# An expert stage over 15 pieces of tokens grouped by expert in place of 32 dense pairs

## The edit

The gate's choices are turned into a place for every (token, choice) in a table of HBM that holds each expert's tokens together. After the second layernorm, each block's rows (128 values and four of bookkeeping) are written to their two places by indirect copies from GpSimd, eight for each block. Once all four blocks are placed, DVE works out a plan of 15 pieces (expert, first row, biases, filled rows; enough for any split of 4096 choices over 8 experts), and the expert stage runs over the pieces. For each, GpSimd issues one indirect copy for the 512 rows, one for the expert's split weights (1 MB, which it stored to HBM during attention), and four that scatter the gated results to HBM. PE turns rows on the way in and results on the way out. At the end both results of each token are read back and added to the residual. The table is filled with zeros at the start by one copy of the ACT queue.

```diff
+N_TILES = (TOPK * T + E * (QB - 1)) // QB
...
+ROW = D + 4
+XG_ROWS = (E + 1) * T
+W_BUFS = 4
...
+        _when = (N_STEPS + k for k in range(1, 17))
...
+                                 "logits", "route", "shares", "top", "choose", "rank")):
...
+        x_sorted = nc.dram_tensor("x_sorted", (XG_ROWS, ROW), F32).ap()
+        w_dram = nc.dram_tensor("w_dram", (E * P, 4 * F), F32).ap()
+        mid_dram = nc.dram_tensor("mid_dram", (T, D), F32).ap()
+        y_dram = nc.dram_tensor("y_dram", (TOPK * T, D), F32).ap()
...
+                    if what == "project":
                         sp.wait_ge(misc_read, MISC_USE[what, a])
+                        sp.dma_start(mid_v[:, TB * a:TB * a + TB, :], x_sb[:, TB * a:TB * a + TB, :]).then_inc(mid_stored, 16)
...
+            sp.wait_ge(mid_stored, 16 * NB)
+            sp.wait_ge(xn2_ready, NB)
+            sp.dma_start(x_sb[:], mid_dram.rearrange("(p i) d -> p i d", i=NT)).then_inc(mid_back, 16)
+            sp.wait_ge(expert_done, N_TILES)
+            for b in range(2):
+                sp.wait_ge(y_sent[b], 16 * TB * ((N_TILES + 1 - b) // 2))
+            for c in range(NB):
+                for k in range(TOPK):
+                    sp.dma_start(y_back[:, k, TB * c:TB * c + TB, :],
+                                 y_dram[T * k:T * k + T, :].rearrange("(p i) d -> p i d", i=NT)[:, TB * c:TB * c + TB, :]
+                                 ).then_inc(y_in[c], 16)
+            for c in range(NB):
+                sp.wait_ge(out_ready, c + 1)
+                sp.dma_start(out.rearrange("a (p i) d -> p (a i) d", i=NT)[:, TB * c:TB * c + TB, :],
+                             x_sb[:, TB * c:TB * c + TB, :]).then_inc(out_stored, 16)
...
+            def send_rows(j):
+
+                pool.wait_ge(slots_ready, j + 1)
+                for k in range(TOPK):
+                    for i in range(TB):
+                        nc.gpsimd.indirect_dma_start(x_sorted, bass.IndirectOffsetOnAxis(slots[:, j, k, i:i + 1].bitcast(U32), 0),
+                                                     xn[:, j % 2, i, :], None).then_inc(rows_sent[j], 16)
...
+            def store_weights(e):
+
+                if e >= 2:
+                    pool.wait_ge(w_stored[e % 2], 16 * (e // 2))
...
+                    hi, lo = (w_split2[:, e % 2, layer, r] for r in range(2))
...
+                pool.wait_ge(w_split, 2 * e + 2)
+                nc.gpsimd.dma_start(w_dram[P * e:P * e + P, :], w_out[:, e % 2, :]).then_inc(w_stored[e % 2], 16)
+
+            pool.wait_ge(sorted_zeroed, 16)
+            send_rows(0)
+            send_rows(1)
+            pool.wait_ge(wt_read, EARLY_W)
+            pool.wait_ge(misc_read, MISC_USE["expert_weights", W_GROUPS - 1])
+            pool.wait_ge(q_ready, NB)
+            for e in range(E):
+                store_weights(e)
+                if e == 3:
+                    send_rows(2)
+            send_rows(3)
+
+            def load_parts(t):
+                if t >= W_BUFS:
+                    pool.wait_ge(expert_done, t - W_BUFS + 1)
+                nc.gpsimd.indirect_dma_start(w_parts[:, t % W_BUFS].rearrange("p l r f -> p (l r f)"), None, w_dram,
+                                             bass.IndirectOffsetOnAxis(w_index[:, t:t + 1].bitcast(U32), 0)
+                                             ).then_inc(parts_in[t % W_BUFS], 16)
+
+            def load_rows(t):
+                if t >= 2:
+                    pool.wait_ge(x_split, t - 1)
+                nc.gpsimd.indirect_dma_start(x_rows[:, t % 2, :], None, x_sorted.rearrange("(r k) c -> r (k c)", k=TB),
+                                             bass.IndirectOffsetOnAxis(x_index[:, t:t + 1].bitcast(U32), 0)
+                                             ).then_inc(rows_in[t % 2], 16)
+
+            def send_y(t):
+                pool.wait_ge(y_gated, t + 1)
+                for i in range(TB):
+                    nc.gpsimd.indirect_dma_start(y_dram, bass.IndirectOffsetOnAxis(goes_to[:, t, i:i + 1].bitcast(U32), 0),
+                                                 y_rows[:, t % 2, i, :], None, bounds_check=TOPK * T - 1,
+                                                 oob_is_err=False).then_inc(y_sent[t % 2], 16)
+
+            pool.wait_ge(w_stored[0], 16 * E // 2)
+            pool.wait_ge(w_stored[1], 16 * E // 2)
+            pool.wait_ge(plan_w, 1)
+            load_parts(0)
+            for b in range(NB):
+                pool.wait_ge(rows_sent[b], 16 * TOPK * TB)
+            pool.wait_ge(plan_x, 1)
+            load_rows(0)
+            load_parts(1)
+            load_rows(1)
+            for m in range(N_TILES + 3):
+                if m + 2 < N_TILES:
+                    load_rows(m + 2)
+                    load_parts(m + 2)
+                if m >= 3:
+                    send_y(m - 3)
...
+            act.wait_ge(zeros_ready, 4)
+            nc.scalar.dma_start(x_sorted.rearrange("(p a) c -> p (a c)", p=P).rearrange("p (a c) -> p a c", c=TB * ROW),
+                                zeros[:].rearrange("p (a c) -> p a c", a=1).to_broadcast([P, XG_ROWS // P // TB, TB * ROW])
+                                ).then_inc(sorted_zeroed, 16)
...
+            act.wait_ge(plan_b1, 1)
+            for m in range(N_TILES + 2):
+                if m >= 2:
+                    act.wait_ge(expert_done, m - 1)
+                    if m >= 4:
+                        act.wait_ge(y_turned, m - 3)
+                    nc.scalar.activation(yT[:, m % 2, :], pv[:], ACT.Identity, bias=b2_of[:, m - 2:m - 1]).then_inc(y_copied, 1)
...
+                if what == "choose":
+
+                    wide4 = [P, TB, E]
...
+                    step(nc.vector.tensor_tensor(picked[:], chosen[:, 0], chosen[:, 1], ALU.add))
...
+                if what == "rank":
+
+                    rank_ps = misc[:, 0:TB * E].rearrange("p (i e) -> p i e", e=E)
+                    if a == NB - 1:
+                        nc.vector.tensor_copy(count[:], misc[:, TB * E:TB * E + E])
+                    nc.vector.tensor_tensor(place_f[:], rank_ps, ebase[:].rearrange("p (a e) -> p a e", a=1)
+                                            .to_broadcast([P, TB, E]), ALU.add).then_inc(misc_read, 1)
+                    dve.wait_ge(misc_read, MISC_USE[what, a])
+                    step(nc.vector.tensor_tensor(place_k[:], chosen[:], place_f[:].rearrange("p (k i) e -> p k i e", k=1)
+                                                 .to_broadcast([P, TOPK, TB, E]), ALU.mult))
+                    step(nc.vector.tensor_reduce(slot_f[:], place_k[:], AX_X, ALU.add))
...
+            def plan():
...
+            def split_rows(t):
+
+                dve.wait_ge(x_turned, t + 1)
+                nc.vector.tensor_copy(x_parts[:, t % 2, 0], misc[:]).then_inc(x_rounded, 1)
+                dve.wait_ge(x_rounded, t + 1)
+                nc.vector.tensor_tensor(x_parts[:, t % 2, 1], misc[:], x_parts[:, t % 2, 0].bitcast(F32),
+                                        ALU.subtract).then_inc(x_split, 1)
+
+            def row_targets(t):
+
+                dve.wait_ge(rows_in[t % 2], 16 * (t // 2 + 1))
+                meta = x_rows[:, t % 2, :].rearrange("p (i c) -> p i c", c=ROW)
+                step(nc.vector.tensor_scalar(goes_f[:], meta[:, :, D + 1], expert_of[:, t:t + 1], float(T), ALU.not_equal, ALU.mult))
...
+                step(nc.vector.tensor_scalar(goes_to[:, t, :], goes_f[:], NOWHERE, None, ALU.add))
+
+            def gate_rows(t):
+
+                dve.wait_ge(y_turned, t + 1)
+                if t >= 2:
+                    dve.wait_ge(y_sent[t % 2], 16 * TB * (t // 2))
+                nc.vector.tensor_tensor(y_rows[:, t % 2], misc4, share[:, t, :].rearrange("p (i d) -> p i d", d=1)
+                                        .to_broadcast([P, TB, D]), ALU.mult).then_inc(y_gated, 1)
 
...
+            plan()
+            for s in range(2):
+                dve.wait_ge(w_stored[s], 16 * E // 2)
+            row_targets(0)
+            split_rows(0)
+            for m in range(N_TILES + 3):
+                if 0 <= m - 3 < N_TILES:
+                    gate_rows(m - 3)
+                if 0 <= m - 1 < N_TILES:
+                    h_rest(m - 1, 1)
+                if m + 1 < N_TILES:
+                    row_targets(m + 1)
+                    split_rows(m + 1)
+                if m < N_TILES:
                     h_rest(m, 0)
+
+            dve.wait_ge(mid_back, 16)
+            for c in range(NB):
+                x_c = x_sb[:, TB * c:TB * c + TB, :]
+                dve.wait_ge(y_in[c], 16 * TOPK)
+                step(nc.vector.tensor_tensor(x_c, x_c, y_back[:, 0, TB * c:TB * c + TB, :], ALU.add))
+                nc.vector.tensor_tensor(x_c, x_c, y_back[:, 1, TB * c:TB * c + TB, :], ALU.add).then_inc(out_ready, 1)
...
+                if what == "rank":
+                    pe.wait_ge(picked_ready, a + 1)
+                    to = misc[:, 0:TB * E]
```

(138 more changed lines are left out.)

197 lines of the change are left out of this document (90 added, 107 removed).

## The program it belongs to

```python
def _L0_ffn_ref(x, gate_w, w1, b1, w2, b2):
    logits = jnp.einsum('bsd,ed->bse', x, gate_w)          # 8 experts
    probs = jax.nn.softmax(logits, axis=-1)
    topk_probs, topk_idx = jax.lax.top_k(probs, 2)
    oh = jax.nn.one_hot(topk_idx, 8, dtype=x.dtype)
    h = jnp.einsum('bsd,fed,bske->bskf', x, w1, oh)        # 128 -> 512
    h = _gelu(h + jnp.take(b1, topk_idx, axis=0))
    y = jnp.einsum('bskf,def,bske->bskd', h, w2, oh)       # 512 -> 128
    y = y + jnp.take(b2, topk_idx, axis=0)
    return jnp.sum(y * topk_probs[..., None], axis=-2)
```

## The kernel as it stood

| | us |
|---|---|
| time, median of 3 (lowest to highest) | 534.51 (533.69 to 535.01) |
| the profiled execution, its own time | 534.47 |
| its span in the trace | 532.7 |
| PE busy | 483.6 (91%) |
| ACT busy | 446.3 (84%) |
| DVE busy | 317.0 (60%) |
| GpSimd (POOL) busy | 56.2 (11%) |
| mean DMA rate over the span | 36 GB/s |
| DMA rate in the first two of 40 slices | 200 and 173 GB/s |
| store of one output block, 256 KB, issue to landing | 2.4 |

### One profiled run, no edit

One profiled execution on the slowest core, in us unless ns is written; L12 is line 12 of the kernel. 1 busy time (PEld: TensorE's weight loads), 2 busy tenths in 40 slices (PEclk: granted clock), 3 DMA queues, 4 the chain that ended last, 5 costly groups with the idle time before them and its releaser, 6 DMA issues.

```text
span 532.7 us, 8957 instructions
## 1 busy us (share of the span) xinstructions
PE 483.6 (91%) x3416; PEld 253.7 (48%) x3416; DVE 317.0 (60%) x704; ACT 446.3 (84%) x552; POOL 56.2 (11%) x56
## 2 busy tenths in 40 slices
PE   1976979879999998999999999999999999999995
PEld 1865222222313232221312222278888888888884
DVE  6888683586534655433332124279887768776674
ACT  1559889878898998999999999998787798878873
POOL 5110000200000006000001300195000000000000
PEclk9988999999999999999999999999999999999999
DMA  7502000000000100000000300011113112111210
GB/s 200 173 3 60 25 18 19 11 7 11 9 9 11 60 11 2 13 8 3 6 6 3 69 0 12 1 30 41 60 41 72 47 39 71 51 41 40 80 39 20
DMA packets 17739, 18.96 MB, mean 36 GB/s; under 512 B 2256, under 2 KB 11392, under 8 KB 17568
## 3 DMA queue, kind: packets, MB, share of 16 engines
q1 hardware_dynamic: 17696, 18.39, 12.8%
HBM read 15.17 MB, written 1.11 MB: 31 GB/s over the span
## 4 chain that ended last, share of the span: by engine, by line
PE 50%; ACT 23%; issue 9%; DVE 4%; ACTq 0%; DVEq 0%
ACT probs L507 22%; PE ring L1120 16%; PE pv L1137 16%; PE pv L1099 9%; PE ring L1082 5%; PE misc L920 2%; DVE probs L894 2%; PE misc L1030 1%; PE misc L1009 1%; PE misc L1019 1%; PE ring L1137 0%; DVE norm L904 0%; DVE x_sb L871 0%; DVE rs L554 0%; DVE h_lo L883 0%
## 5 line engine op out<-in xcount | busy, mean ns | idle before, releaser
L507 ACT ACTIVATE probs<-ring 128x1024 f32<-128x1024 f32 (+10 forms) x316 | 270.4, 1016 | 22.6 <-PE ring L1082 21.9
L1099 PE MATMUL pv<-probs,v_op 128*32 128x512 f32 (+11 forms) x1376 | 158.6, 533 | 10.0 <-DVE probs L894 8.6
L1082 PE MATMUL ring<-q_op,k_op 64*128 64x512 bf16 (+11 forms) x688 | 106.3, 348 | 12.6 <-ACT probs L507 6.2
L519 ACT ACTIVATE h_sb<-ring,b1T 128x512 f32<-128x512 f32 x128 | 80.8, 682 | 28.2 <-PE ring L1120 28.1
L894 DVE TENSOR_TENSOR probs<-probs,mask 128x400 f32<-128x400 f32 (+11 forms) x76 | 47.4, 645 | 84.7 <-ACT probs L507 84.5
L1082 PEld LDWEIGHTS ring<-q_op,k_op 64*128 64x128 bf16 x688 | 26.9, 93 | 140.1 <-ACT probs L507 119.5
L1120 PE MATMUL ring<-x_parts,w_parts 128*128 128x512 f32 x384 | 92.6, 390 | 0.0
L883 DVE TENSOR_TENSOR h_lo<-h_sb,h_hi 128x1024 fp32r<-128x1024 f32 x64 | 80.6, 1259 | 16.8 <-ACT h_hi L524 16.1
L1137 PE MATMUL pv<-h_hi,w_parts 128*128 128x512 f32 x248 | 82.7, 394 | 0.0
L1120 PEld LDWEIGHTS ring<-x_parts,w_parts 128*128 128x128 f32 x384 | 72.0, 188 | 15.9 <-issue 1.0
L524 ACT CAST h_hi<-h_sb 128x1024 fp32r<-128x1024 f32 x64 | 67.3, 1051 | 2.0
(11 more groups left out here) (132 smaller groups left out, 336.6 us busy)
## 6 DMA issues: line engine op xcount, KB each, us to landing
gb<-gates_dram SPq DMA_DIRECT2D x32, 256.0 KB, 3.2
raw<-in_L_ffn_w_dram SPq DMA_DIRECT2D x16, 256.0 KB, 3.0
sums<-o_sb SPq DMA_DIRECT2D x128, 16.0 KB
x_sb<-_attn_hidden_states_dram SPq DMA_DIRECT2D x4, 256.0 KB, 3.6
limrow<-limit_dram SPq DMA_DIRECT2D x1, 1024.0 KB, 8.9
out_dram<-x_sb SPq DMA_DIRECT2D x4, 256.0 KB, 2.4
wqkv<-in_L_attn_Wq_dram SPq DMA_DIRECT2D x1, 64.0 KB, 3.6
wqkv<-in_L_attn_Wk_dram SPq DMA_DIRECT2D x1, 64.0 KB, 3.4
```

The source lines that it names most:

```text
L507: nc.scalar.activation(to, of, ACT.Exp).then_inc(ring_drained, 1)
L519: ins = nc.scalar.activation(h_sb[:, m % 2, f, :], ring[:, s % 3, k, :], ACT.Gelu_apprx_tanh, bias=b1T[:, FT * (m % E) + f:FT * (m % E) + ...
L1082: ins = nc.tensor.matmul(to, k_op[rows, 2 * g + c, P * kt:P * kt + P], q_op[rows, u % 2, c, c0:QB], start=True, stop=True, tile_position=( ...
L1099: ins = nc.tensor.matmul(pv[32 * k:32 * k + 32, c0:QB], v_op[:, kt, col:col + 32], probs[:, n % 3, k, c0:QB], start=(kt == 0), stop=(kt == ...
```

## On the chip

Run time went up by 2.7%.

| | before | after |
|---|---|---|
| time, median of 4, us | 534.76 | 549.09 |
| span of the profiled execution, us | 532.7 | 547.1 |
| its own time, us | 534.47 | 548.86 |

The ratio is 1.0271 (95% interval 1.0245 to 1.0298): 14.3 us slower.

A forecast was written before the change was run, and what follows sets the result against it. GpSimd's indirect copies were taken to bound the pieces: start at 401 us, 15 times 7.8 to 518, then 6, 7, 10 and 4 give 545 of span, 547 us timed, between 523 and 575; slower 0.74.

The forecast's parts named there:

- The start of the pieces: From the last copy out of attention at 349 us to the first expert work, forecast at about 401 us.
- moves: First step after the last copy out of attention at 349 us, forecast to take 5.3 us.
- normalising: Four normalise parts after the moves, before projection and second norm, forecast at 5 us.
- the small steps up to the first scatter: Projection, second norm, gating and ranks, some 80 small steps with larger ones between, about 26 us in all, to 385 us.
- scatters, landing, gather, turning and splitting: Last block's path into the first piece: 10 us for scatters and 6 to the first matmul.
- Losing cover: Dense pairs no longer fill the last block's preparation, since the first gather needs every token's place; gives back much of the saving.
- 1.3 us for an indirect copy: Guessed cost of each indirect copy issued by GpSimd, twice the 0.66 us per queued copy of the moves.
- GpSimd as the limit: In the pieces, six indirect copies take 7.8 us against TensorE's 6.6 and VectorE's 6; 15 pieces take 117 us, to 518.
- four scatters and their landing: After the last piece's second layer, turn and gating (6 us), forecast to add 7 us.
- The tail: After the last scatters land: 2 MB read back at 200 GB/s, 10 us, then last adds and store, 4 us.
- What might have made the fast side slower: Points against the 520 us case: a cold tensor engine after fifty idle microseconds and 1.5 MB of traffic per piece.
- the strongest way to the other side: Indirect copies cost at most 0.66 us, pieces run at 6.6 us, scatters and tail shrink some 8: 520 us; faster had 0.22.

## Review

### Why the prediction was right, and which of its steps was not

**The cause.** The change is 14.3 us slower although it removes 92 us of matmuls (17 of 32 pairs of a block and an expert, 5.44 us each). No piece can start until the last block is ranked and written, and GpSimd's issue of indirect copies sets the end of the expert stage. Three spans add up to the difference. With the dense pairs merely held back until the last block had its gates, the dense kernel's span was 565.9 us, 33.2 more than 532.7. Grouping then starts its first piece at 399.9 us where that kernel starts its first pair at 380.9, 19.0 more. From there to the end it needs 147.2 us where the held dense kernel needs 185.0, 37.8 less. 33.2 + 19.0 - 37.8 = 14.4, the difference of 547.1 and 532.7. The last of the three would be larger without the scatters: with each piece's results stored by one plain copy of SyncE, which leaves them out of their places, the span was 517.8 us, 29.3 less, and the time 519.96 us, 2.6% faster than before. So 52.2 us are lost ahead of the first piece and 29.3 to the scatters. Each is more than the 14.3 that decide the sign; that it turns was measured for the scatters alone.

**The start of the pieces: right in sum, partly by luck.** Predicted 401 us, measured 399.9. The sum went along one chain from the last copy out of attention: moves, normalising, small steps, eight scatters, a landing, a gather. It set out from 349 us and the chain from 346.3. The moves took 9.9 us and not 5.3, since they also have to land (4.0 us); normalising took 5.0, as said; the small steps up to the first scatter took 19.0 and not 26; scatters, landing, gather, turning and splitting took 19.7 and not 16. The misses cancel. Losing cover was seen, and the run with the dense pairs held back shows that it is real (569.15 against 534.11 us), not a cost that the busy engines had been paying anyway.

**1.3 us for an indirect copy: right for most, though a guess.** It was taken as twice the 0.66 us of a queued copy of SyncE. The traces show 0.98 us of GpSimd's time and 0.30 between, 1.29 us, for a copy that meets nothing; the 78 copies issued between 421.1 and 531.2 us took 1.41 us each on average. It is mostly a price for an instruction: with 64 rows in place of 128 the 0.98 became 0.91. The Trainium skill, in "DMA: Bandwidth & Descriptors", section "SWDGE vs HWDGE vs iDMA", says that a DMA issued by GpSimd has its descriptors computed by code on that engine. The Trainium skill says on the same page, in the section "Anatomy of one DMA — SWDGE (gpsimd) path", that many descriptors can be emitted before their number shows in the cost; the 0.07 us between 64 and 128 rows agree with this.

**What the guess left out.** Some copies are longer, up to 2.04 us. In the changed kernel 19 copies after 400 us took more than 1.15 us; each began while DVE computed the low part of the hidden values (1.2 us for 128x1024) and ended 0.8 to 0.9 us after that instruction. When DVE has no more of them, copies take 0.98 us again. This adds 12.6 us to GpSimd's time; it is read from the times of the rows, and no run took the DVE instruction away.

**GpSimd as the limit: right in kind, wrong in shape, and its end met by luck.** The prediction had GpSimd pace all 15 pieces at 7.8 us from 401 us on, the pieces over at 518 us, and then 6 us of last work and 7 for four scatters and their landing. Those four scatters it counted twice, since 15 times six copies holds them already. Instead the first eight pieces ran at 6.4 us, TensorE's own period (6.6 in the sum), since GpSimd has no results to scatter before 421 us. Then it was behind: the rest came at 7.8 to 9.8 us, the last piece began at 504.2, and 20 scatters were issued from 504.8 us on. The sum's end, 401 + 117 + 6 + 7 = 531 us, still fell on the measured landing of the last scatter, 532.4 us. Of the 90 copies, 5 had already started by 401 us, and the other 85 at 1.29 us are 110 us and not 117. To these came the 12.6 us of long copies and 7.6 us in which GpSimd waited, before 418 us, for DVE to free the buffers of rows. The sum had neither; it had 13 us in series behind the last piece, of nearly the same size. From 421.1 us on GpSimd goes from copy to copy with only the 0.30 us between.

**The tail: right.** Reading back, adding and storing: 14 predicted, 14.7 measured (532.4 to 547.1).

**What might have made the fast side slower did little.** The first block of 12 matmuls took 4.48 us and not 2.97, after 55 us at a granted clock of 0.53 of 2.4 GHz: under 2 us lost. The 1.5 MB of traffic a piece: with the weight gathers cut from 1 MB to 32 KB the kernel still took 547.89 us. Indirect copies at 0.66 us, the strongest way to the other side, were priced at 520 us. That the kernel with the scatters replaced by plain copies took 519.96 us confirms that TensorE's period then paces the pieces (6.4 us to the last), but not the price of 520: there the scatters were gone and not cheap, and the gathers kept their cost.

**A wait that misleads.** DVE waits 27.5 us for scatters to land, which reads as too few buffers. With eight buffers in place of two this wait is gone and the time is 549.82 us, the same. It was the issue queue, seen one engine further on; with the buffers there, DVE waits 18.6 us for gathers out of the same queue. What pointed to it was the chain of waits, which in this stage goes mostly from one GpSimd issue to the next, with 0.30 us between.

### What to carry to other kernels

Sparse work saves only on the engine that did the dense work: count the instructions that the grouping adds on the engine that must issue them, here 6 indirect copies of 1.29 us against a saving that leaves 6.4 us of TensorE time a piece, and add the last ones, which nobody covers. Read the mean of such an instruction beside its median (here 1.13 against 0.985 us for a scatter), and look what another engine does when the long ones run. Ask next what ran beside the old stage: a stage that needs all its input before it can start takes away the cover of the last block's preparation, and this alone cost the dense kernel 35 us. When a buffer wait, a weight wait and an issue chain all show in one stage, take them away one at a time; only one of these three moved the end.

### What the runs showed of the hardware

- An indirect copy of 128 rows holds GpSimd for 0.95 to 1.1 us, whether it moves rows of 512 B (scatter of results), 528 B (scatter of tokens), 2.1 KB (gather of rows) or 8 KB (gather of weights), with 0.30 us to the next. With 64 rows of 512 B it is 0.91 us.
- An indirect copy that GpSimd begins while DVE runs the subtraction `h_lo` (128x1024, 1.2 us) ends 0.8 to 1.0 us after the subtraction does, and so takes up to 2.04 us in the changed kernel.
- A second copy on ACT's DMA queue, issued 0.6 us after one of 9.7 MB that lands in 29 to 31 us, held ACT for 19.6 us. The first alone held it for 0.57 us. Which of the two copies was the reason was not tried.
- The 9.7 MB of zeros written at the start delayed attention by nothing that can be seen: the last copy out of it is at 345.5 us, before the change at 348.4.
